# Seven 512-column products per tile in the stage that closes the second attention and places the tokens, ahead of TensorE's wait for the normalised tile

### What does this kernel compute?

```python
x = _layernorm(x + linear_attention(x))                 # x is (4, 1024, 256), float32
x = _layernorm(x + softmax_attention(x, ctx_1024))      # the last part of this: y @ W_proj + b_proj, the sum, the norm
scores = sigmoid(x @ router_weight.T)                   # 16 experts in 4 groups
sc = scores + e_bias                                    # the best 2 groups, then the best 4 experts in them
tw = scores of the chosen, divided by their sum, times 2.5
routed = sum over the chosen of tw * (silu(x @ gate.T) * (x @ up.T)) @ down.T
shared = (silu(x @ sh_gate.T) * (x @ sh_up.T)) @ sh_down.T
x = _layernorm(x + routed + shared)
```

### Which lines change?

Ahead of `turn(n)`, for every tile but the first, TensorE now issues seven products of the identity with 512 columns of `xT` (float32), in turn into the two banks of `ps_t`. The transposes of `turn(n)` overwrite them, and nothing reads them. `xT[:, (n - 1) % 2]` is the transposed tile before. The wait for `t_done`, which frees `ps_t`, moves ahead of these products, and so ahead of the wait for `normed`.

```diff
     H_SLOTS = 4
+    FILLERS = 7
...
+            def fill(n):
+
+                pe.wait_ge(t_done, n)
+                for a in range(FILLERS):
+                    nc.tensor.matmul(ps_t[:, a % CT], ident[:, :], xT[:, (n - 1) % 2, a % CT], start=True, stop=True)
+
             def turn(n):
+                if n:
+                    fill(n)
                 pe.wait_ge(normed, n + 1)
-                if n:
-                    pe.wait_ge(t_done, n)
                 for a in range(CT):
```

### What did one profiled run look like?

One profiled execution on the slowest core, in us unless ns is written; L12 is line 12 of the kernel. 1 busy time (PEld: TensorE's weight loads), 2 busy tenths in 40 slices (PEclk: granted clock), 3 DMA queues, 4 the chain that ended last, 5 costly groups with the idle time before them and its releaser, 6 DMA issues. The chain is left out here.

```text
span 1889.1 us, 35086 instructions
## 1 busy us (share of the span) xinstructions
PE 1614.5 (85%) x11388; PEld 944.5 (50%) x11388; DVE 1225.3 (65%) x3556; ACT 879.9 (47%) x1424; POOL 594.4 (31%) x830
## 2 busy tenths in 40 slices
PE   6968999999688878998998999999667767899991
PEld 4646676777455512332333333332344544788881
DVE  7964554555489886886887888884366653125454
ACT  5534554555233304665665566667321221455550
POOL 2115424330233152111111111112164555036665
PEclk9989999999899958998999899999767777999995
DMA  5689766664258745565445365413355533568984
GB/s 172 215 206 159 123 105 116 104 117 140 66 184 229 233 75 72 121 108 97 83 82 128 71 113 101 81 65 105 126 176 154 166 125 112 185 210 264 285 267 141
DMA packets 188060, 268.34 MB, mean 142 GB/s; under 512 B 46658, under 2 KB 147874, under 8 KB 181246
## 3 DMA queue, kind: packets, MB, share of 16 engines
q1 hardware_dynamic: 154334, 187.84, 38.1%
q0 software_dynamic: 21840, 64.00, 16.0%
q10 hardware_dynamic: 11728, 14.37, 3.0%
HBM read 145.46 MB, written 120.27 MB: 141 GB/s over the span
## 5 line engine op out<-in xcount | busy, mean ns | idle before, releaser
L1464 ACT ACTIVATE sa_prob<-sa_ps_s 128x1024 f32<-128x1024 f32 (+3 forms) x480 | 376.3, 825 | 283.1 <-PE sa_ps_s L1373 200.8
L1523 DVE CUSTOM_DVE_ANT_0 sa_ps_m<-sa_ps_m,sf_later 128x282 f32<-128x282 f32 (+4 forms) x640 | 278.4, 461 | 55.3 <-PE sa_ps_m L1346 53.9
L1526 DVE TENSOR_REDUCE sa_piece_max<-sa_ps_m 128x1 f32<-128x512 f32 x384 | 259.2, 688 | 43.7 <-PE sa_ps_m L1346 43.2
L1500 POOL TENSOR_SCALAR_AFFINE_SELECT sa_prob<-sa_prob 128x256 f32<-128x256 f32 x256 | 102.2, 406 | 501.2 <-ACT sa_prob L1464 498.6
L1346 PE MATMUL sa_ps_m<-sa_k,sa_q 96*128 96x512 bf16 (+4 forms) x768 | 210.5, 335 | 20.9 <-DVE sa_max_parts L1554 7.4
L1346 PEld LDWEIGHTS sa_ps_m<-sa_k,sa_q 96*128 96x128 bf16 x768 | 66.5, 99 | 241.0 <-issue 110.1
L2221 POOL DMA_INDIRECT mo_picked<-s_ys,mh_row x128 | 125.5, 981 | 134.0 <-DMA s_ys<-mo_y 96.2
L689 ACT ACTIVATE la_phi_kT<-la_ps_kT 128x512 f32<-128x512 f32 x128 | 76.4, 597 | 185.6 <-PE la_ps_kT L625 185.6
L1373 PE MATMUL sa_ps_s<-sa_q,sa_k 99*128 99x512 bf16 (+3 forms) x672 | 160.8, 333 | 2.1 <-ACT sa_prob L1464 2.0
L736 DVE TENSOR_TENSOR la_att<-la_ps_att,lf_cap 128x512 f32<-128x512 f32 x128 | 88.3, 690 | 106.0 <-PE la_ps_att L644 106.0
L644 PE MATMUL la_ps_att<-la_phi_qT,la_phi_kT 128*128 128x128 f32 x1024 | 146.4, 287 | 11.4 <-issue 10.6
(11 more groups left out here) (272 smaller groups left out, 3023.0 us busy)
## 6 DMA issues: line engine op xcount, KB each, us to landing
s_xs<-sa_zero SPq DMA_DIRECT2D x16, 1152.0 KB, 4.5
mo_rows<-s_xs SPq DMA_DIRECT2D x72, 256.0 KB, 4.2
s_ys<-mo_y SPq DMA_DIRECT2D x72, 256.0 KB, 3.0
la_q<-s_q_parts POOLq DMA_DIRECT2D x72, 128.0 KB, 6.0
la_k<-s_k_parts POOLq DMA_DIRECT2D x72, 128.0 KB, 7.8
sa_q<-s_q_parts SPq DMA_DIRECT2D x72, 128.0 KB, 5.2
sa_k<-s_k_parts SPq DMA_DIRECT2D x66, 128.0 KB, 7.2
s_y<-la_y SPq DMA_DIRECT2D x16, 512.0 KB, 3.3
```

The lines of the kernel that those rows point to most:

```text
L1464: nc.scalar.activation(dst, src, ACT.Exp, scale=HD ** -0.5).then_inc(expd[s], 1)
L1500: nc.gpsimd.affine_select(out=square, in_=square, compare_op=ALU.is_ge, fill=0.0, base=0, pattern=[[0, 2], [1, P]], channel_multiplier=-1) ...
L1523: nc.vector.tensor_tensor_reduce(ps_m[:, s, 0:hi - lo], ps_m[:, s, 0:hi - lo], later[:, BANK + lo - first:BANK + hi - first], 1.0, -BIG, A ...
L1526: nc.vector.tensor_reduce(piece_max[:, j, t, n:n + 1], ps_m[:, s, 0:hi - lo], AX.X, ALU.max).then_inc(piece_done[s], 1)
```

### How fast was the old version?

| what | value |
|---|---|
| time before, median of 3 runs | 1897.41 us (1894.74 to 1898.38) |
| the profiled execution's own time | 1890.88 us |
| its span in the profile | 1889.1 us |
| TensorE busy, share of the span | 1614.5 us, 85% |
| VectorE busy | 1225.3 us, 65% |
| mean granted TensorE clock, whole span | 0.915 |
| mean granted TensorE clock, 1350 to 1606 us | 0.73 |
| TensorE busy, 1350 to 1606 us | 178.18 of 256 us |

### What happened to the run time?

Run time went down by 0.74%.

| | before | after |
|---|---|---|
| median | 1896.85 us (1894.74 to 1898.38, 4 runs) | 1882.18 us (1881.33 to 1885.89, 4 runs) |
| ratio | | 0.9926, 95% interval 0.9909 to 0.9942 |
| the profiled execution's own time | 1890.88 us | 1885.89 us |
| first output product of the stage to the first product of the routed experts | 1340.09 to 1612.39: 272.3 us | 1348.31 to 1606.58: 258.3 us |
| five intervals between transposes, tiles 2 to 7 | 1405.10 to 1555.17: 150.1 us | 1413.48 to 1550.47: 137.0 us |

The kernel became 14.7 us faster by the medians. The two profiled spans differ by only 4.9 us, because in the profiled execution after, the stage began 8.2 us later; nothing that runs ahead of it was changed. So the stage is compared by itself: it is 14.0 us shorter, and 13.1 us of that lie in five intervals.

The account below looks back on a forecast made before the run. It took TensorE's chain to the next normalised tile, mostly at half clock, to set the span. Seven tiles, half of them saving 0.6 us, made about 2 us; it forecast 1894 us, between 1880 and 1901.

Parts of the forecast that it names:

- no change: Whole kernel: the time stays within 0.2% of the kernel before; chance 0.51, against 0.37 faster and 0.12 slower.
- What bounds the stage: TensorE's chain after each wait, mostly at half clock, leads to the next normalised tile, so its length counts for the span.
- The length of the seven products: In TensorE's 6.82 us wait: seven 512-column products take about 3.1 to 3.3 us, leaving some 3.6 us idle.
- What it made of 3.6 idle microseconds: Before the transposes: clock already down in about half the tiles, falling soon after in the others, saving perhaps 0.6 us each.
- The upper case: Clock stays up through TensorE's chain: some 6 us per tile, six tiles, up to 36 us, about 1862 us; one in six.
- The slower ending: Clock falls and rises later in TensorE's chain: six tiles run up to 1.5 us more at half clock, 1904 us.

### Why was the prediction right in its range and wrong in its size?

The prediction gave 1894 us, within 1880 to 1901, with "no change" as the likeliest case. The measured 1882.18 us lies in that range, 12 us below the forecast. It lies there by the width of the range, for the sum behind the forecast gave 2 us and 14.7 came.

**The main cause of the outcome: the seven wide products keep TensorE at its full clock of 2.4 GHz until the normalised tile is there, so that the chain behind the wait starts at full clock.** Before, it ran mostly at 1.2 GHz: transposes 1.97 us, router products 3.59. After, the transposes took 1.09 us, the router products 1.96 in three of the five intervals, and the mean granted clock of those intervals rose from between 0.72 and 0.79 to between 0.88 and 0.94. The stage became 14.0 us shorter in the traces. With only the wait moved and no products the kernel took 1896.1 us, against 1896.6 before; with twenty 16-column products in the same wait, which occupied TensorE for up to 6.26 us but did not hold its clock, 1896.93 us.

**What bounds the stage: right.** The prediction said that the chain from the transposes to the next normalised tile sets the pace and that it ran mostly at half clock. With the clock at 1.00 throughout (one more product, in the wait for the copy) the interval between tiles was 26.65 us, against 29.0 to 30.6 before.

**The length of the seven products: wrong, and this is the step that failed.** The prediction read the row "128x512 f32 x4, 1.88 us" as four products, and made the seven 3.1 to 3.3 us long, with some 3.6 us of the wait left idle. In that row a float32 product is two matmul records: the loop there issues two products, and the row counts four. The seven products were 14 records and took 6.17 us, 0.88 us each, so that 0.8 to 1.0 us was left idle. That they still ended before the tile arrived, as the prediction said, is luck: by an estimate from these 0.88 us, one product more would have filled the rest of the wait.

**What it made of 3.6 idle microseconds: right for that length.** It said that the clock would be down before the transposes in about half of the tiles and fall soon after in the rest, for some 2 us in all. Four products are about as long as it had thought seven to be: put in place of the seven, they took 3.60 us and left 3.4 to 3.6 idle. The clock was down at the transposes in four of six tiles, the router products ran at half clock in all six, and the time was 1896.67 us, ratio 0.9993 (0.9978 to 1.0007).

**The upper case, a clock that stays up, put at 36 us and one chance in six: the mechanism right, the size too high.** One more 512-column product, in TensorE's wait for the copy of the transposed tile, brought that case about, and the kernel took 1875.97 us, about 21 us less than before (0.0112 of 1896.6). The prediction had halved TensorE's durations tile by tile, some 6 us each, and had allowed only in passing that VectorE might then set the pace. An interval became 3.4 us shorter: VectorE works without a pause from the scores to the next sum, 5.9 us, and TensorE then waits 1.12 us for it. The changed kernel comes close to that, 26.76 us, in three of the five intervals, although its clock falls for some 3 us in each. In the other two the clock fell ahead of the router products, which then took 3.60 us, and the interval 28.4.

**The slower ending, 1904 us from a later rise of the clock: it did not come.** In the five intervals of the changed kernel the clock was down for 3 to 7 us in the middle of the chain. It was back 8 to 9 us after the transposes began, against 9 to 13 before. Two of the prediction's figures do not follow from its own terms, which changes nothing here: 2 us off 1897 is 1895, not 1894, and 1.5 us more at half clock in six tiles loses 4.5 us, or 9 if all of it is counted, so 1902 or 1906, not 1904.

The Trainium skill says in "TensorE: Matmul & The Clock Gate", Part 1, "What's actually happening", that "the default state is throttled, and activity releases the throttle". The traces here agree as to wide products: granted clock 1.00 over the intervals with both waits filled by them, 0.72 to 0.79 with both empty. If busy time in the profile is taken for that activity, the trace with the thin products differs: the clock was down (0.51) in a slice in which TensorE was busy all the time.

### What carries over to other kernels?

Here a wait of TensorE that ends in a chain on the critical path cost more than its own length, because the clock fell in it: with the wait filled an interval took 2.6 us less on average. Wide products whose results nobody reads can pay there, but filling half of the wait bought nothing here. Before sizing such a filling, take the duration of one product from a row and count the records that a product makes, by the loop that issues them. And ask what comes next: here, at 26.65 us an interval, TensorE waited for VectorE, and 21 us came of an expected 36.

### What did the runs show of the hardware that was not expected?

Beside the seven, a single product (1.02 us in its row) in the 1.1 us wait for the copy kept the clock at 1.00 through five intervals of 26.7 us, where without it the clock fell in each of them. Whether its place or the mere eighth product does this was not tested. With twenty 16-column products in place of the seven, the clock fell in two tiles 2.5 to 2.7 us after they began, while TensorE was busy in every slice; so how long TensorE stands still does not tell by itself whether the clock holds. And this stage, ahead of which no kernel differs, began anywhere from 1340.1 to 1348.3 us in the six profiled executions: a difference of 14 us in one stage is better read from that stage than from the spans.
